# Mixture-of-experts slots of 256 rows instead of 128, with a second array for the scatter-adds

## The diff under test

A slot holds 256 rows, two per partition, and there are 39 slots. The hidden layer is formed turned: W1 blocks are the stationary operand and 256 tokens move, so the hidden units lie on partitions, the bias goes into ScalarE's gelu, and the 8 transposes are gone. VectorE then makes the high part and the low part. W1 is loaded anew for every slot on ScalarE's queue, two slots ahead; W2 is still loaded once per expert. The two halves of a slot are scattered into sum_dram and more_dram. The attention stage clears more_dram, and pads the regions to 256 rows. In the tail GpSimd adds more_dram to the loaded sums by accumulating loads; all 8 groups get their residual from VectorE and are stored plainly.

```diff
+SUBS = 2
+TROWS = SUBS * P
-SLOTS = (2 * B * P + E * (P - 1) + E - 2) // P
+SLOTS = (2 * B * P + E * (TROWS - 1) + E - 2) // TROWS
-LOADED = 10 * 16
+LOADED = 4 * 16
-ADDED = 4
+ADDED = 0
...
+    def load_first(self, eng, j, row):
+        for n, to in enumerate((self.w1_hi, self.w1_lo)):
+            at = slice(j * WIDE, j * WIDE + WIDE)
+            one = row + n if isinstance(row, int) else eng.snap(row + n)
+            eng.dma_start(to[:, at].bitcast(F32), self.w_split[bass.ds(one, 1), :, :].rearrange("a p n -> p (a n)")).then_inc(self.w1_in[j], 16)
...
-        for n, to in enumerate((self.w1_hi, self.w1_lo, self.w2_hi, self.w2_lo)):
+        for n, to in ((2, self.w2_hi), (3, self.w2_lo)):
...
+            def clear_more(g):
+                row = g * GT if isinstance(g, int) else sp.snap(g * GT)
+                sp.dma_start(more_dram[bass.ds(row, GT), :].rearrange("(b p) d -> p b d", p=P),
+                             pads[:, 0:D].unsqueeze(1).to_broadcast([P, GB, D])).then_inc(cleared, 16)
...
-            sp.wait_ge(added, 16 * SLOTS)
+            sp.wait_ge(added[0], 16 * SLOTS)
             for g in range(NG):
                 sp.dma_start(sum_all[:, g, :, :], rows_of(sum_dram, g)).then_inc(sum_in[g], 16)
...
+                for u in range(SUBS):
+                    if not (fixed and s < 1):
+                        pool.wait_ge(added[u], s * 16)
+                    pool.wait_ge(y_ready, s * SUBS + u + 2)
+                    if not fixed:
+                        carry(pool, cells[:, 7 + u, :])
+                    pool.indirect_dma_start(
+                        out=(sum_dram, more_dram)[u], out_offset=bass.IndirectOffsetOnAxis(ap=token[:, j, u:u + 1], axis=0),
+                        in_=y[:, j, u, :], in_offset=None, compute_op=ALU.add).then_inc(added[u], 16)
...
+            pool.wait_ge(added[1], 16 * SLOTS)
+            for g in range(NG):
+                pool.wait_ge(sum_in[g], 16)
+                pool.dma_start(sum_all[:, g, :, :], rows_of(more_dram, g), accum_op=ALU.add).then_inc(merged[g], 16)
...
             def gelu(s):
-                for a in range(2):
-                    act.wait_ge(h_biased, 2 * s + a + 1)
-                    nc.scalar.activation(hid[:, 512 * a:512 * a + 512], hid[:, 512 * a:512 * a + 512], ACT.Gelu).then_inc(h_ready, 1)
+                at = from_table(act, tables.b1_at, s, (E - 1) * KH)
+                for m in range(KH):
+                    if m % 2 == 0:
+                        act.wait_ge(h_full, s * (KH // 2) + m // 2 + 1)
+                    i = nc.scalar.activation(hT[:, m, :], h_ps[:, m, :], ACT.Gelu, bias=b1_all[:, bass.ds(at + m, 1)])
+                    if m % 2 == 1:
+                        i.then_inc(h_ready, 1)
...
+            def halves(s):
+                for q in range(KH // 2):
+                    part = slice(2 * q, 2 * q + 2)
+                    dve.wait_ge(h_ready, s * (KH // 2) + q + 1)
+                    nc.vector.tensor_copy(hT_hi[:, part, :], hT[:, part, :]).then_inc(hT_hi_ready, 1)
+                    dve.wait_ge(hT_hi_ready, s * (KH // 2) + q + 1)
+                    nc.vector.tensor_tensor(hT_lo[:, part, :], hT[:, part, :], hT_hi[:, part, :].bitcast(F32), ALU.subtract).then_inc(hT_ready, 1)
...
-                    dve.wait_ge(sum_in[first + n], 16)
+                    dve.wait_ge(merged[first + n], 16)
...
+            def hidden(s, j):
+                pe.wait_ge(weights.w1_in[j], (s // 2 + 1) * 32 if isinstance(s, int) else s * 16 + (32 - 16 * j))
+                pe.wait_ge(rT_ready, s + 1)
+                for m in range(KH):
+                    for k in range(KD):
+                        cols = slice(j * WIDE + k * H + m * P, j * WIDE + k * H + m * P + P)
+                        i = three(h_ps[:, m, :], w1_hi[:, cols], w1_lo[:, cols], rT_hi[:, k, :], rT_lo[:, k, :], k == 0, k == KD - 1)
+                    if m % 2 == 1:
+                        i.then_inc(h_full, 1)
+
+            def outputs(s, at, needed):
                 pe.wait_ge(weights.came, needed)
+                for u in range(SUBS):
                     if not (isinstance(s, int) and s == 0):
+                        pe.wait_ge(y_ready, s * SUBS + u)
+                    for k in range(KH):
+                        if u == 0 and k % 2 == 0:
+                            pe.wait_ge(hT_ready, s * (KH // 2) + k // 2 + 1)
+                        rows, cols = slice(u * P, u * P + P), bass.ds(at + D * k, D)
+                        i = three(yo_ps[:, u, 0:D], hT_hi[:, k, rows], hT_lo[:, k, rows], w2_hi[:, cols], w2_lo[:, cols], k == 0, k == KH - 1)
+                    i.then_inc(yo_full, 1)
+
+            def step(s, j, more=True):
+                at, needed = registers(s)
+                hidden(s, j)
+                if more:
+                    transpose_inputs(s + 1 if isinstance(s, int) else pe.snap(s + 1), 1 - j)
+                outputs(s, at, needed)
```

More of the change, by code:

```diff
@@ L49 @@
 PIECES = 2 * WIDE // PIECE
-LOADED = 10 * 16
+LOADED = 4 * 16
 CONSTS = 10
 TAIL = (4, 4)
-ADDED = 4
+ADDED = 0
 TAIL_TILES = max(TAIL) * GB
 assert sum(TAIL) == NG
-TILE_BITS = 7
-assert KD * H == KH * D and 1 << TILE_BITS == P
+TILE_BITS = 8
+assert KD * H == KH * D and 1 << TILE_BITS == TROWS
 EPS = 1e-5
@@ L158, in build @@
     sum_dram = nc.dram_tensor("sum_dram", (B * P + P, D), F32).ap()
-    routed_in = nc.dram_tensor("routed_in", (E * REGION + P, ROW), F32).ap()
+    more_dram = nc.dram_tensor("more_dram", (B * P + P, D), F32).ap()
+    routed_in = nc.dram_tensor("routed_in", (E * REGION + TROWS, ROW), F32).ap()
     w_split = nc.dram_tensor("w_split", (E * 4, P, WIDE), F32).ap()
@@ L168, in build, with __init__ @@
         tables = Tables(keep)
-        tile = keep("tile", [P, 2, ROW], F32)
+        tile = keep("tile", [P, 2, SUBS, ROW], F32)
         tile_in = [whole.enter_context(nc.semaphore(f"tile{j}_in")) for j in range(2)]
[L171 to L175, removed]
+        ring = Ring(nc, whole, keep, w_split)
+        attention(nc, x, ctx_in, Wq, Wk, Wv, Wo, bo, Wg, bg, beta, flat, sum_dram, more_dram, routed_in,
+                  W1, b1, W2, b2, w_split, ident, cells, ring, tables, tile, tile_in)
+        experts(nc, routed_in, ident, cells, ring, tables, tile, tile_in, sum_dram, more_dram, gamma, flat)
 class Ring:
-    def __init__(self, nc, whole, keep, w_split, b1, b2):
+    def __init__(self, nc, whole, keep, w_split):
         self.w1_hi, self.w1_lo = keep("w1_hi", [P, RING * WIDE], F32R), keep("w1_lo", [P, RING * WIDE], F32R)
         self.w2_hi, self.w2_lo = keep("w2_hi", [P, RING * WIDE], F32R), keep("w2_lo", [P, RING * WIDE], F32R)
-        self.b1, self.b2 = keep("b1_all", [P, RING * H], F32), keep("b2_all", [P, RING * D], F32)
+        self.b1, self.b2 = keep("b1_all", [P, E * KH], F32), keep("b2_all", [P, E * D], F32)
         self.came = whole.enter_context(nc.semaphore("expert_in"))
-        self.w_split, self.b1_src, self.b2_src = w_split, b1, b2
+        self.w1_in = [whole.enter_context(nc.semaphore(f"w1_{j}_in")) for j in range(2)]
+        self.w_split = w_split
+    def load_first(self, eng, j, row):
[3 more added lines that the diff above has]
+            eng.dma_start(to[:, at].bitcast(F32), self.w_split[bass.ds(one, 1), :, :].rearrange("a p n -> p (a n)")).then_inc(self.w1_in[j], 16)
     def load(self, eng, e, awaited=True):
@@ L220, in __init__ @@
         self.b2_at = keep("b2_at", [P, SLOTS], I32)
+        self.w1_row = keep("w1_row", [P, SLOTS], I32)
         self.end_slot = keep("end_slot", [P, E], I32)
@@ L278, in attention @@
         pads, ids = sb("pads", [P, ROW]), sb("ids", [P, NG, GB, 2])
+        b1_rows = sb("b1_rows", [E * KH, P])
         wg = sb("wg", [P, KD, E])
@@ L446, in turn @@
                     store_z(ago)
+                    clear_more(ago)
                 if more:
@@ L461, in turn @@
                         sp.wait_ge(half, (NG - 1) * (PIECES // 2) * 32)
+                    weights.load_first(sp, 0, 0)
                     weights.load(sp, 0, False)
@@ L496, in _ @@
             store_z(NG - 1)
+            clear_more(NG - 1)
+            sp.dma_start(more_dram[B * P:B * P + P, :], pads[:, 0:D]).then_inc(cleared, 16)
             pad(sp, 0, E // 2)
@@ L500, in _ @@
             sp.wait_ge(tables_ready, 1)
+            rows = [sp.value_load(tables.x_row[0:1, bass.ds(s, 1)], min_val=0, max_val=E * REGION) for s in range(2)]
             sp.wait_ge(scattered, 16 * 2 * GB * NG)
-            for s in range(2):
-                row = sp.value_load(tables.x_row[0:1, bass.ds(s, 1)], min_val=0, max_val=E * REGION)
-                sp.dma_start(tile[:, s, :], routed_in[bass.ds(row, P), :]).then_inc(tile_in[s], 16)
+            for s, row in enumerate(rows):
+                sp.dma_start(tile[:, s, :, :], routed_in[bass.ds(row, TROWS), :].rearrange("(p u) n -> p u n", u=SUBS)).then_inc(tile_in[s], 16)
+            sp.wait_ge(b1_ready, 1)
+            sp.wait_ge(b2_in, 16)
+            sp.wait_ge(cleared, 16 * NG + 16)
```

(152 more changed lines are left out.)

57 lines of the change are left out of this document (22 added, 35 removed).

## The computation

```python
x = x + xattn(layernorm(x), ctx, Wq, Wk, Wv, Wo, bo)     # 16 heads of 64
t = layernorm(x)                                         # enters the expert layer
logits = t @ Wg + bg                                     # 8 experts
top2_vals, top2_idx = top_k(logits, 2)
combine = one_hot(top2_idx) weighted by softmax(top2_vals)
h = gelu(t @ W1[e] + b1[e])                              # 256 -> 1024, exact gelu
y = h @ W2[e] + b2[e]                                    # 1024 -> 256
out = sum over e of combine[e] * y[e]
return x + (layer_norm(t + out) * gamma + beta)
```

## Where the time went without the edit

| | |
|---|---|
| time, median of 3 | 1159.0 us |
| profiled execution | 1163.49 us, its span 1161.8 us |
| TensorE busy | 1078.1 us (93%) |
| VectorE / ScalarE / GpSimd busy | 678.6 / 585.8 / 608.1 us |
| first instructions of slot 0 | 625.63 us from the span's start |
| last slot's weighted output written by VectorE | 1115.20 us |

### One profiled run, no edit

How to read it: one execution, slowest core, us unless ns; L and a number is a source line. 1 busy time by engine, 2 the same in 40 slices (tenths; PEclk the granted TensorE clock), 3 DMA queues, 4 the chain that set the end, 5 groups by cost and what they waited for, 6 DMA issues and landing times. The chain is left out here.

```text
span 1161.8 us, 27816 instructions
## 1 busy us (share of the span) xinstructions
PE 1078.1 (93%) x8102; PEld 937.9 (81%) x8103; DVE 678.6 (58%) x1587; ACT 585.8 (50%) x1423; POOL 608.1 (52%) x860
## 2 busy tenths in 40 slices
PE   5999999999999999999996999999999999999930
PEld 3788888888888888888775999998889999999930
DVE  4655667657667676666753555555455555555548
ACT  3666666666666666666611343443334334344315
POOL 1555767786776878767832334334334343344321
PEclk9999999999999999999988999999999999999975
DMA  8324254442533544244475536236556254652256
GB/s 246 136 91 146 74 175 148 152 163 93 189 115 135 172 126 154 81 151 140 135 241 160 128 77 168 40 77 167 145 137 165 36 151 97 167 150 45 32 158 144
DMA packets 96440, 154.19 MB, mean 133 GB/s; under 512 B 12816, under 2 KB 63376, under 8 KB 96400
## 3 DMA queue, kind: packets, MB, share of 16 engines
q1 hardware_dynamic: 72016, 124.16, 32.7%
q0 software_dynamic: 13872, 19.87, 9.9%
q10 hardware_dynamic: 10512, 9.65, 3.2%
HBM read 88.43 MB, written 65.22 MB: 132 GB/s over the span
## 5 line engine op out<-in xcount | busy, mean ns | idle before, releaser
L612 POOL TENSOR_TENSOR probs<-probs,row_rec 128x512 f32<-128x512 f32 x128 | 132.3, 1039 | 120.5 <-DVE row_rec L830 120.3
L1337 ACT ACTIVATE hid<-hid 128x512 f32<-128x512 f32 x142 | 89.8, 632 | 172.1 <-DVE hid L1399 172.1
L696 ACT ACTIVATE probs<-s_ps,neg_max 128x128 f32<-128x128 f32 x512 | 147.2, 386 | 42.9 <-DVE neg_max L893 42.9
L1474 PE MATMUL yo_ps<-w_hi,hT_hi 128*128 x568 | 165.0, 291 | 2.8 <-issue 1.6
L893 DVE TENSOR_REDUCE neg_max<-s_ps 128x4 f32<-128x512 f32 x128 | 82.4, 686 | 143.6 <-PE s_ps L1043 143.4
L1476 PE MATMUL yo_ps<-w_hi,hT_lo 128*128 x568 | 159.5, 281 | 0.0
L1475 PE MATMUL yo_ps<-w_lo,hT_hi 128*128 x568 | 159.2, 280 | 0.0
L208 POOL TENSOR_TENSOR cells<-cells 128x1 f32<-128x1 f32 x194 | 37.7, 194 | 224.4 <-DMA sum_dram<-y,token 100.0
L1332 ACT ACTIVATE hT_hi<-ht_ps 128x512 fp32r<-128x512 f32 x142 | 77.1, 595 | 118.6 <-PE ht_ps L1511 118.6
L1286 POOL DMA_INDIRECT sum_dram<-y,token x71 | 113.1, 1593 | 39.8 <-issue 32.3
L1399 DVE TENSOR_TENSOR hid<-h_ps,b_all 128x512 f32<-128x512 f32 x142 | 98.2, 692 | 59.6 <-PE h_ps L1476 42.3
(11 more groups left out here) (195 smaller groups left out, 2690.3 us busy)
## 6 DMA issues: line engine op xcount, KB each, us to landing
stage<-in_L_ffn_W SPq DMA_DIRECT2D x16, 1024.0 KB, 6.5
w_split<-piece_hi SPq DMA_DIRECT2D x64, 256.0 KB, 2.3
w_split<-piece_lo SPq DMA_DIRECT2D x64, 256.0 KB, 2.4
w_hi<-w_split SPq DMA_DIRECT2D x32, 512.0 KB
w_lo<-w_split SPq DMA_DIRECT2D x32, 512.0 KB
tile<-routed_in ACTq DMA_DIRECT2D x69, 129.0 KB, 2.1
tokens<-in_x SPq DMA_DIRECT2D x8, 512.0 KB, 3.6
x_bo<-in_x SPq DMA_DIRECT2D x8, 512.0 KB, 3.7
```

The costliest lines, as they stand in the source:

```text
L612: pool.tensor_tensor(probs[:, m % 2, a, :, :], probs[:, m % 2, a, :, :], row_rec[:, a, :].unsqueeze(2).to_broadcast([P, GB, P]), ALU.mult) ...
L696: last = nc.scalar.activation(probs[:, m % 2, a, b, :], s_ps[:, a, b, :], ACT.Exp, bias=neg_max[:, a, b:b + 1])
L1337: nc.scalar.activation(hid[:, 512 * a:512 * a + 512], hid[:, 512 * a:512 * a + 512], ACT.Gelu).then_inc(h_ready, 1)
L1474: mm(out, a_hi, b_hi, start=start, stop=False)
```

## Measured

The edit cost 1.4% of the run time.

The kernel after takes 1176.28 us (median of 4 runs, 1174.74 to 1178.92), where the kernel before takes 1159.49 us beside it. The ratio is 1.0141, with a 95% interval of 1.0121 to 1.0161: slower by 1.4%, where 1156 us and a gain were the likeliest case.

A forecast was written before the change was run, and what follows sets the result against it. TensorE alone was taken to set the expert loop's pace. The terms summed as 1159 - 22 + 5 + 2 + 15 = 1159 us, with a lean to 1156 us; range 1137 to 1177, faster 0.53, same 0.1, slower 0.37.

The forecast's parts named there:

- What bounds the loop, and the matmul count: Expert loop: TensorE sets the pace; a slot takes some 11.7 us, 39 slots 456 us instead of 478, 22 us less.
- The stall between hidden layer and output: Expert loop: gelu, copy and subtraction of the last quarter outlast four transposes, stalling TensorE 0 to 0.3 us per slot, 5 us in all.
- W1's loads, the strongest way to the slower side: Expert loop: W1's loads and scatters slow each other; slot 12.4 us, 27 us more, time 1183 us; no separate chance given.
- The tail: End of kernel: 15 us lost, from 13 us net for accumulating loads, 4.9 us for four residual additions, less 3 us.
- the 3 us back: Tail: an earlier start gives back 3 us of the loss.
- The lean to 1156 us: End of kernel: plain stores end sooner than accumulating ones, so the time leans from 1159 to 1156 us.
- The 2 us for doubled padding: Doubled padding, counted among what eats into the loop's gain: 2 us more.
- the loop's gain, put at 17 us net: Expert loop: 22 us less for the slots, with 5 us of TensorE stall set against it.

## Review

### Why the prediction was wrong

The main cause of the slower kernel: accumulating loads of the second array, 4.2 MB, stand on the path of the end and cost 17.4 us (without them the kernel took 1160.56 us, ratio 0.9991 instead of 1.0141), while the expert loop, which was to pay for them, gained only 2.9 us, because VectorE's last cast in each slot is held up by GpSimd's product of b2 with the weight. With that product let go by the first quarter of the hidden layer instead of the last, the kernel took 1163.67 us (ratio 1.0012), 15 us less. With both costs gone, and the second array's part of the output with them, it took 1147.8 us (ratio 0.9879).

- **What bounds the loop, and the matmul count: the size failed.** The forecast took TensorE as the bound and 11.7 us for a slot of 256 rows, 22 us less over the loop. The bound was right: with the product moved, TensorE is busy for 180 of 180 us. The sum for the slot was too low: the forecast's own figures, 96 matmuls 0.12 us apart and four transposes of 0.11 us, add to 11.96 us, and with the product moved a slot takes 11.94 us. So the slots alone are worth some 12 us (478 us before, less 39 times 11.94 us), not 22. From the first transposes to the last matmul that loop is 18.0 us shorter than before (471.1 instead of 489.2 us); the other 6 us lie outside the steady pace of the slots and stood in no term.
- **The stall between hidden layer and output: the step that failed in its mechanism.** The forecast said 0 to 0.3 us per slot and 5 us in all, for gelu, copy and subtraction of the last quarter. It costs 0.40 us per slot (12.34 less 11.94), 15.6 us over 39 slots. The three operations were costed one by one and not against what else starts at that moment. GpSimd's product of b2 with the weight waits for the same last hidden matmul, and the cast beside it takes 0.91 instead of 0.43 us. With the product moved, TensorE's list of waits shows none for this chain.
- **W1's loads, the strongest way to the slower side.** The forecast priced it at 12.4 us per slot if these loads and the scatters slowed each other. The slot did take 12.34 us, but for another reason, so that the figures agree is chance: with the product moved, the loop moves 265 GB/s at 82% DMA and TensorE never waits.
- **The tail.** The forecast was 15 us: 13 for the loads, 4.9 for four residual additions, 3 back for the earlier start. Measured, 17.6 us. With the accumulating loads left out the kernel was 17.4 us faster, 16.7 us of it in the tail; with four groups added by stores again it was some 5 us faster, the price of the four additions. The loads' start is 5.7 us earlier in the span, 2.9 us of that from the loop's end, so the 3 us back were right. The loads were mis-sized by some 4 us: the plain loads share the DMA engines with them (the slowest took 18.6 us to land, and 9.8 us with the accumulating loads left out), and the last accumulating load could not be issued before 22 us had passed.
- **The lean to 1156 us.** It took 3 us off because plain stores would end sooner than accumulating ones. They gave nothing back: with four groups stored by accumulating again, the end from the first gamma on was 4.9 us shorter, no less than what the four additions cost.
- **The stage ahead of the loop.** The 2 us for doubled padding cannot be seen: the first slot starts 0.1 us later, and over the seven profiles of kernels with the padding between 0.7 us earlier and 1.4 us later.
- **The range.** 1176.28 us lies inside 1137 to 1177, at its edge, but the lean to faster was wrong: the loop's gain, put at 17 us net, was 2.9 us (slot 10 us and stall 11 us worse, 6 us better outside the steady slots), and the tail was 2.6 us worse than forecast.

The hold-up itself is what the Trainium skill, "SBUF — State Buffer", section "Who interferes with whom", describes: VectorE and GpSimd share one pair of SBUF ports, a cast between two SBUF tensors can take that pair, and whichever instruction started first keeps it for its whole length. The trace agrees: in the kernel after the cast ends 0.29 us after the product's end (909.72 to 910.01), and with the product moved, 0.28 us after it (910.46 to 910.74), however long it had been waiting by then. No run tells this lock from another way in which one engine could hold up the other.

### What to carry to other kernels

When a new serial step is put on TensorE's path (here gelu, cast, subtraction), look for what else the same semaphore releases on a neighbouring engine; a wait that is three counts lower was worth 15 us here. A second accumulator that takes writes off a chain has to be folded back at the end, and where that end is on the critical path its price is that of the DMA engines, 17 us for 4.2 MB here; the first array's loads pay too, as they share them. Keep the second array in place while its price is measured: with both halves of a slot scattered into one array, each after the one before, the loop took 72 us longer (558.3 instead of 486.2 us).

### What the hardware showed that was not expected

A cast of 128x512 float32 within SBUF takes 0.42 to 0.43 us alone, 0.91 us when it starts 0.80 us into GpSimd's product, and 1.57 us when it starts 0.37 us into it. The subtraction of the same size keeps its 0.69 us there, but in those slots none starts inside the product. With both halves scattered into one array one did, 0.26 us into a product of 1.12 us, and took 1.41 us:

```profile
635.05 1.12 POOL L1336 TENSOR_TENSOR b2w<-b_all,meta 128x512 f32<-128x512 f32 x1 [19.66 <-PE h_ps L1516]
635.31 1.41 DVE L1439 TENSOR_TENSOR hT_lo<-hT,hT_hi 128x512 fp32r<-128x512 f32 x1
```

Eight plain loads of 512 KB brought the DMA engines to 400 GB/s over 10 us of the tail with the accumulating loads left out. Together with the accumulating loads the stretches show 308 and then 246 GB/s at a full DMA share, and the last accumulating load took 11.5 us to land.

Scatters in one chain, each waiting for the one before, took 5.3 us apiece amid the loop's loads in the rows shown, and 3.8 us in the quiet tail.
